# A fused graph and expert kernel: centred key and query weights, old scores first, tiles 2 and 3 apart

## The diff under test

- The mean is no longer taken off the rows before keys and queries are made. GpSimd makes the matrix I - 1/128 early, TensorE multiplies it into the key and query weights in the middle of the first graph layer, ScalarE copies the product back, and the plain rows of x2 are turned. `rows_normed` (the features) and the 0.5 terms move behind the combining.
- Keys and queries alternate between two banks; the order of all engines is rearranged so that `keys_queries` and `features_back` come earlier.
- The logits of the first expert layer get their bias in ScalarE's copy, and a matmul with a summing matrix in place of a transpose adds their two parts, so VectorE's two additions go. ScalarE loads its table for the exponential before the logits are there.
- The last group of four experts of tile 3 is computed and combined in two pieces of two (`last_experts`).
- Ten score blocks in place of seven, listed in `ATTEND` (source tile, bank, target tiles from, to), those that need no tile-3 keys first; products with features start as soon as a block's exponential is there.
- The diagonal matrices and their four matmuls go; VectorE instead adds the row's own place to the transposed mask (four operations in the first expert layer).
- Tiles 0 and 1 still end as a pair; tiles 2 and 3 end each alone, and the first hidden product by halves takes the turning of tiles 2 and 3 between its parts.

```diff
@@ -89,6 +90,11 @@
 LG_BANKS = [3, 4]
 LG_BACK = [2, 4]
 TILE_BANK = [4, 0, 2, 0]
+LAST_BANK = 3
+KQ_BANK = [5, 4]
+PV2_BANK = [0, 0, 1, 6]
+ATTEND = [(0, 2, 0, 2), (1, 2, 0, 2), (2, 5, 0, 3), (0, 3, 2, 3), (1, 3, 2, 3), (3, 7, 0, 3),
+          (0, 2, 3, 4), (1, 3, 3, 4), (2, 5, 3, 4), (3, 4, 3, 4)]
...
-        diag = xbo
+        centre = xf[:, 0, :]
...
@@ -470,12 +491,12 @@
             pool.wait_ge(S["ld_rows"], 16)
             for n in range(T):
                 nc.gpsimd.tensor_tensor(v_sb[:, n, :], v_sb[:, n, :], r_("bv"), ALU.add).then_inc(S["v_biased"], 1)
+            nc.gpsimd.tensor_scalar(centre, ident, 1.0 / D, 0.0, ALU.subtract, ALU.add).then_inc(S["centre_made"], 1)
...
             for c in range(WD_CHUNKS, 16):
                 split(c)
             power("ln2b")
-            pool.wait_ge(S["lone_made"], 1)
-            pool.wait_ge(S["x1_made"], 2)
-            for t in range(T):
-                last = nc.gpsimd.tensor_tensor(diag[:, t, :], ident, lone[:, t:t + 1].to_broadcast([P, P]), ALU.mult)
-            last.then_inc(S["diag_made"], 1)
+            pool.wait_ge(S["ln2"], 4)
             for c in range(16, 21):
                 split(c)
             power("f0")
-            for c in range(21, N_CHUNKS):
-                split(c)
+            split(21)
+            split(22)
             power("f1")
             norms(0)
+            split(23)
             norms(1)
+            norms(2)
             power("f2")
-            norms(2)
             power("f3")
             norms(3)
             power("ln4a")
             power("ln4b")
+            power("ln4c")
...
@@ -593,7 +611,8 @@
             def logits_copy(hf):
                 act.wait_ge(S["lg0_mm"], hf + 1)
-                nc.scalar.copy(lgT[:, half_cols(hf)], ps[0:2 * E, LG_BANKS[hf], front]).then_inc(S["lg0_copied"], 1)
+                nc.scalar.activation(lgT[:, half_cols(hf)], ps[0:2 * E, LG_BANKS[hf], front], ACT.Identity,
+                                     bias=l_("bg0")[0:2 * E, :]).then_inc(S["lg0_copied"], 1)
...
@@ -640,6 +659,8 @@
                     outputs_copy(0, 1)
                 if k == 6:
                     attended_copy(0)
+                    act.wait_ge(S["wkq_mm"], 1)
+                    nc.scalar.copy(l_("wkq"), ps[:, 7, 2 * P:4 * P]).then_inc(S["wkq_made"], 1)
...
@@ -676,7 +697,10 @@
                 hidden_first(1, c)
             high_part(22)
             high_part(23)
-            logits_copy(1)
+            act.wait_ge(S["h0_act"], 2 * KT)
+            act.wait_ge(S["warmed"], 2)
+            nc.scalar.activation(warm[:, :], warm[:, :], ACT.Exp).then_inc(S["warmed"], 1)
+
             def features_copy(t):
                 act.wait_ge(S["f_tr"], t + 1)
                 nc.scalar.copy(xT[:, tok(t)], ps[:, 7, 0:P]).then_inc(S["f_copied"], 1)
@@ -684,52 +708,62 @@
             def lengths(t):
                 act.wait_ge(S["kq_mm"], t + 1)
+                bank = KQ_BANK[t % 2]
                 for i in range(2):
-                    last = nc.scalar.activation(squares[:, 2 * t + i, :], ps[:, 5, i * D:(i + 1) * D], ACT.Square,
+                    last = nc.scalar.activation(squares[:, 2 * t + i, :], ps[:, bank, i * D:(i + 1) * D], ACT.Square,
                                                 accum_out=ss[:, t, i:i + 1])
                 last.then_inc(S["kq_ss"], 1)
-                nc.scalar.copy(kqT[:, 1, tok(t)], ps[:, 5, 2 * D:3 * D]).then_inc(S["q_copied"], 1)
+
+            def queries_copy(t):
+                act.wait_ge(S["kq_mm"], t + 1)
+                nc.scalar.copy(kqT[:, 1, tok(t)], ps[:, KQ_BANK[t % 2], 2 * D:3 * D]).then_inc(S["q_copied"], 1)
             def keys_normed(t):
                 act.wait_ge(S["kq_root"], t + 1)
...
-            def attend(i, j, bank, cols):
-                act.wait_ge(S["at2_mm"], i + 1)
-                nc.scalar.activation(prob2[:, j, cols], ps[:, bank, cols], ACT.Exp, scale=rs[:, j, 1:2])\
-                    .then_inc(S["exp2"], 1)
+            def attend(i):
+
+                j, bank, a, b = ATTEND[i]
+                act.wait_ge(S["at2_mm"], {0: 2, 3: 5}.get(i, i + 1))
+                act.wait_ge(S["kq_root"], j + 1)
+                nc.scalar.activation(prob2[:, j, a * P:b * P], ps[:, bank, attended_cols(i)], ACT.Exp,
+                                     scale=rs[:, j, 1:2]).then_inc(S["exp2"], 1)
             features_copy(0)
             lengths(0)
+            queries_copy(0)
+            logits_copy(1)
+            features_copy(1)
             logits_function(1)
-            features_copy(1)
             keys_normed(0)
             lengths(1)
+            queries_copy(1)
             keys_copy(0)
             keys_normed(1)
+            keys_copy(1)
             features_copy(2)
-            keys_copy(1)
             lengths(2)
+            queries_copy(2)
+            attend(0)
+            features_copy(3)
+            attend(1)
             keys_normed(2)
+            lengths(3)
             keys_copy(2)
-            t = T - 1
-            features_copy(t)
-            attend(0, 0, 2, old)
-            attend(1, 1, 3, old)
-            lengths(t)
-            attend(2, 2, 4, old)
-            keys_normed(t)
-            keys_copy(t)
-            attend(3, t, 7, slice(0, N))
-            for j in range(t):
-                attend(4 + j, j, 2 + j, new)
-            act.wait_ge(S["warmed"], 2)
+            queries_copy(3)
+            keys_normed(3)
+            attend(2)
+            attend(3)
+            keys_copy(3)
+            for i in range(4, len(ATTEND)):
+                attend(i)
+            act.wait_ge(S["warmed"], 3)
             nc.scalar.activation(warm[:, :], warm[:, :], ACT.Gelu).then_inc(S["warmed"], 1)
             for i in range(2):
...
-            nc.vector.tensor_scalar(lone[:, :], mx[:, :, 0, 0], LEAST_MAX, None, ALU.is_lt).then_inc(S["lone_made"], 1)
+            then(nc.vector.tensor_scalar(lone[:, :], mx[:, :, 0, 0], LEAST_MAX, -MASKED, ALU.is_lt, ALU.mult))
...
                 hidden_low(0, c)
             normalise(1, 0)
             normalise(1, 1)
-
-            def logits_top(x_, bias, x_lo, tiles=range(T)):
-
+            dve.wait_ge(S["sb_mm"], STEPS * 2)
+            for t in range(T):
+                nc.vector.scalar_tensor_tensor(out=maskT[:, t, tok(t)], in0=identb[:, :], scalar=lone[:, t:t + 1],
+                                               in1=maskT[:, t, tok(t)], op0=ALU.mult, op1=ALU.add)\
+                    .then_inc(S["own_made"], 1)
+
+            def logits_top(lg, tiles=range(T)):
...
                 tiles, some = range(2 * hf, 2 * hf + 2), tiles_of(hf)
                 dve.wait_ge(S["lg0_tr"], hf + 1)
-                lg = ps[:, LG_BACK[hf], 0:4 * E].rearrange("p (t e) -> p t e", t=2)
-                logits_top(lg[:, :, 0:E], r_("bg0"), lg[:, :, E:2 * E], tiles)
-                nc.vector.tensor_tensor(prob[:, some, :], logit[:, some, :], top[:, some, 0:1].to_broadcast([P, 2, E]),
+                lg = first_lg(hf)
+                logits_top(lg, tiles)
+                nc.vector.tensor_tensor(prob[:, some, :], lg, top[:, some, 0:1].to_broadcast([P, 2, E]),
                                         ALU.subtract).then_inc(S["lg0_shift"], 1)
+
+            def first_tops(hf):
+                top_numbers(first_lg(hf), range(2 * hf, 2 * hf + 2))
...
+            def add_expert(t, half, i):
+
+                bank, e = TILE_BANK[t] + half, half * EH + i
+                if t == T - 1 and e >= E - 2:
+                    bank, i = LAST_BANK, i - 2
+                return nc.vector.scalar_tensor_tensor(
+                    out=x2[:, t, :], in0=ps[:, bank, i * D:(i + 1) * D], scalar=gate[:, t, e:e + 1],
+                    in1=(x1 if e == 0 else x2)[:, t, :], op0=ALU.mult, op1=ALU.add)
+
             def combine(t, half):
                 dve.wait_ge(S["gm2"], 2 * t + half + 1)
-                for e in range(half * EH, (half + 1) * EH):
-                    ins = nc.vector.scalar_tensor_tensor(
-                        out=x2[:, t, :], in0=ps[:, TILE_BANK[t] + half, (e % EH) * D:(e % EH + 1) * D],
-                        scalar=gate[:, t, e:e + 1], in1=(x1 if e == 0 else x2)[:, t, :],
-                        op0=ALU.mult, op1=ALU.add)
-                    if e % EH < EH - 1:
+                for i in range(EH):
+                    if t == T - 1 and half and i == EH // 2:
+                        dve.wait_ge(S["gm2"], 2 * T + 1)
+                    ins = add_expert(t, half, i)
+                    if i < EH - 1:
                         then(ins)
                 ins.then_inc(S["combined"], 1)
                 dve.wait_ge(S["combined"], 2 * t + half + 1)
...
-            def rows_centred(t):
+            def rows_normed(t):
...
+                nc.vector.scalar_tensor_tensor(out=xf[:, t, :], in0=f_sb[:, t, 0:D], scalar=0.5,
+                                               in1=x2[:, t, :], op0=ALU.mult, op1=ALU.add).then_inc(S["fs_made"], 1)
+
+            def rows_statistics(t):
```

(252 more changed lines are left out.)

133 lines of the change are left out of this document (76 added, 57 removed).

## The computation

```python
x = x + _L0_gnn_ref(_layernorm(x), ..., adj, ...)      # 8 heads, masked softmax
x = x + _L0_ffn_ref(_layernorm(x))                     # H = gelu(x W1 + b1); the best of 8 experts by H Wg + bg, y = p (H Wd[e] + bd[e])
x = x + _L1_gnn_ref(_layernorm(x), adj, Wq, Wk)
x = x + _L1_ffn_ref(_layernorm(x))                     # the two best of 8 experts, each gelu(x W1 + b1) W2 + b2
...
def _L1_gnn_ref(features, adj, Wq, Wk):
    Qn = _cos_normalize(features @ Wq.T)               # rows over their length, at least 1e-4
    Kn = _cos_normalize(features @ Wk.T)
    att = jnp.where(adj > 0, Kn @ Qn.T, NEG)
    att = jax.nn.softmax(att, axis=1)
    prop_fea = att @ features
    adj_mask = (jnp.sum(adj, axis=1) > 0).astype(features.dtype)[:, None]
    prop_fea = adj_mask * prop_fea + (1.0 - adj_mask) * features
    return 0.5 * prop_fea + 0.5 * features
```

## The kernel as it stood

| | us |
|---|---|
| median of 3 runs | 166.1 (164.79 to 167.44) |
| profiled execution | 165.4, span 163.6 |
| PE busy | 148.7 (91%) |
| DVE busy | 116.7 (71%) |
| ACT busy | 94.8 (58%) |
| POOL busy | 85.9 (53%) |

### Profiler output for the unedited kernel

The page is one execution under the profiler, slowest core; times in us unless marked ns, Lnnn a source line. Parts: engine busy times, 40 slices in busy tenths (PEclk is TensorE's granted clock), DMA queues, the critical chain, the costliest instruction groups (busy, mean ns, idle before and its releaser), DMA issues.

```text
span 163.6 us, 2613 instructions
## 1 busy us (share of the span) xinstructions
PE 148.7 (91%) x841; PEld 108.6 (66%) x842; DVE 116.7 (71%) x334; ACT 94.8 (58%) x185; POOL 85.9 (53%) x121
## 2 busy tenths in 40 slices
PE   7897998999986999989996778989999999999971
PEld 2255675565864688767775356948788888888871
DVE  3778997784852345699939911373999699998994
ACT  3367588266785845472153444715894976876800
POOL 8879999659999999995902222120000033123020
PEclk9999999999999999999999999999999999999999
DMA  5996758993009280000000000000000000000002
GB/s 182 336 254 164 168 170 304 271 305 130 2 2 283 105 303 18 0 0 4 2 0 0 0 0 0 4 0 0 0 0 0 2 6 0 0 0 0 0 4 64
DMA packets 6925, 12.61 MB, mean 77 GB/s; under 512 B 1088, under 2 KB 1984, under 8 KB 6848
## 3 DMA queue, kind: packets, MB, share of 16 engines
q1 hardware_dynamic: 6224, 11.86, 23.9%
q0 software_dynamic: 288, 0.30, 0.8%
q10 hardware_dynamic: 400, 0.30, 0.6%
HBM read 10.22 MB, written 0.26 MB: 64 GB/s over the span
## 4 chain that ended last, share of the span: by engine, by line
PE 55%; DVE 12%; POOL 11%; DMA 8%; SPq 6%; ACT 3%; issue 3%; DVEq 0%; POOLq 0%
PE ps L1175 52%; DMA w_raw<-in_chunks 7%; SPq L312 5%; DVE x L990 3%; POOL w_lo L430 2%; DVE x L1138 2%; POOL w_lo L431 2%; DMA x_sb<-in_x 2%; POOL root L418 2%; POOL w_hi L426 1%; POOL bd_st L485 1%; ACT part L589 1%; DVE xn L821 1%; DVE stats L803 1%; SPq L300 1%
## 5 line engine op out<-in xcount | busy, mean ns | idle before, releaser
L447 POOL TENSOR_TENSOR o_sb<-o_sb,part 128x512 f32<-128x512 f32 x5 | 6.9, 1381 | 40.8 <-DVE part L1124 34.7
L853 DVE CUSTOM_DVE_ANT_0 ps<-ps,mask 128x512 f32<-128x512 f32 x32 | 22.0, 704 | 5.6 <-PE ps L1175 5.4
L757 ACT ACTIVATE big<-ps,early_sb 128x512 f32<-128x512 f32 x32 | 20.8, 685 | 8.8 <-PE ps L1175 8.8
L568 ACT ACTIVATE big<-ps 128x1024 f32<-128x1024 f32 x16 | 16.4, 1027 | 5.9 <-PE ps L1175 5.6
L1175 PE MATMUL ps<-q_st,k_st 128*128 128x256 f32 x64 | 18.4, 374 | 0.0
L1175 PE MATMUL ps<-k_st,q_st 96*128 96x512 f32 x32 | 13.9, 455 | 1.2 <-DVE mx L853 0.9
L1175 PE MATMUL ps<-maskT,identb 128*128 128x512 bf16 (+2 forms) x38 | 14.1, 372 | 0.4 <-ACT big L700 0.4
L1087 DVE TENSOR_TENSOR h_lo<-big,h_hi 128x512 fp32r<-128x512 f32 x16 | 12.6, 811 | 1.1 <-ACT h_hi L765 0.8
L1175 PE MATMUL ps<-w_hi,h_hi 128*128 128x512 f32 x32 | 13.2, 412 | 0.0
L1175 PEld LDWEIGHTS ps<-q_st,k_st 128*128 128x128 f32 x64 | 12.5, 195 | 0.8
L1087 DVE TENSOR_TENSOR w_hi<-big,w_hi 128x512 fp32r<-128x512 f32 x16 | 12.4, 810 | 0.5 <-ACT w_hi L765 0.3
(11 more groups left out here) (253 smaller groups left out, 400.6 us busy)
## 6 DMA issues: line engine op xcount, KB each, us to landing
w_raw<-in_chunks SPq DMA_DIRECT2D x12, 256.0 KB, 7.2
adj_sb<-in_adj SPq DMA_DIRECT2D x4, 256.0 KB, 4.7
k_raw<-in_chunks SPq DMA_DIRECT2D x4, 256.0 KB, 3.1
big<-in_chunks SPq DMA_DIRECT2D x4, 256.0 KB, 3.2
late_sb<-in_late SPq DMA_DIRECT2D x1, 984.0 KB, 9.9
sel<-late_sb SPq DMA_DIRECT2D x1, 512.0 KB, 8.9
q_raw<-in_chunks SPq DMA_DIRECT2D x2, 256.0 KB, 4.3
early_sb<-in_early SPq DMA_DIRECT2D x1, 387.0 KB, 3.3
```

The costliest lines, as they stand in the source:

```text
L447: nc.gpsimd.tensor_tensor(acc[:, :], acc[:, :], part[:, e % 2, :], ALU.add).then_inc(S["acc_made"], 1)
L568: nc.scalar.activation(big[:, 2 * h:2 * h + 2, :], ps[:, b:b + 2, :], ACT.Exp, scale=DH ** -0.5)\
L757: nc.scalar.activation(whole[:, c, :], ps[:, (c + 1) % 4, :], ACT.Gelu, bias=e_("fb1", i, E * KT)).then_inc(S["h_act"], 1)
L853: nc.vector.tensor_tensor_reduce(out=ps[:, n % 2, :], in0=ps[:, n % 2, :], in1=mask[:, t, :], scale=1.0, scalar=-3e38, op0=ALU.add, op1=AL ...
```

## Forecast, written ahead of the run

The prediction took a chain of small dependent steps alternating between engines to set the seam's end, not TensorE's total. Its terms, 4 + 2 + 0.3 - 0.8, gave about 5.5 us, so 160.6 us, between 158.0 and 163.8.

## Timing with the edit

The kernel now needs 3.2% less time.

| | before | after |
|---|---|---|
| median | 166.77 us (164.79 to 167.93, 4 executions) | 158.77 us (158.62 to 159.02, 4 executions) |
| profiled execution, span | 165.4 us, 163.6 us | 158.62 us, 156.8 us |
| ratio after to before | | 0.968, 95% interval 0.963 to 0.973 |

What follows compares the result with a forecast made beforehand.

Steps and rivals of the forecast that it cites:

- The gates of tiles 2 and 3 come earlier, 4 us: First expert layer: without logit additions, centring and table load in the path, combining of tiles 2 and 3 ends near 89.4, not 93.4.
- TensorE can follow: Expert groups of tiles 2 and 3: TensorE keeps up, no longer waiting 1.49 us for tile 0's keys before tile 1's.
- The attention gets 2 us: Last combining to last product: 2 us off from earlier copying of tile 3, earlier scores and exponentials, and no own-feature products.
- The seam to the hidden product stays or gives 0.5 us: The 3.6 us from 106.3 to 109.94 stay: tiles 0 and 1 start earlier, VectorE has more small steps; gain 0 to 0.5 us.
- The first graph layer and the mask additions cost 0.5 to 1 us: Centring product and its copy in the first graph layer, plus VectorE's mask additions, together lose 0.5 to 1 us.
- Behind the seam everything arrives nearly whole: Second expert layer: it fills TensorE to the end, so what the seam gains should reach the end nearly whole.
- The granted clock may fall with fewer idle matmuls: Seam: more TensorE waits could lower the clock, adding about 8 us, ending near 168 us; slower by over 2% given 0.04.

## Afterwards

### Why the prediction was right on the time and wrong in its parts

The forecast was 160.6 us, between 158.0 and 163.8; measured was 158.77 us, inside the range, with a ratio to the kernel before of 0.968 (0.963 to 0.973). The main cause of the gain is the seam between the first expert layer and the second graph layer: tile 3's rows are turned and projected directly behind their combining, in place of behind the keys of tile 2. With that order put back alone the changed kernel took 161.97 us, 160.74 in the one execution at the upper clock (a mean granted clock of 0.995 or more, where 1 is 2.4 GHz), against 158.46 to 159.39 in seven such executions with it. The second cause stands at the very end: two small VectorE additions moved away from the last weighing gave 1.0 us by themselves in the kernel before (162.15 to 162.28 us against 163.19 to 163.31 in its fastest four).

- **The gates of tiles 2 and 3 come earlier, 4 us: wrong cause, and too large.** The profiled executions before and after do differ by 3.5 us when tile 3 is combined. But 1.6 us of difference was there at 49 us, mostly since a weight piece landed late in the trace of the kernel before. From the start of tile 2's expert products to tile 3's combining 20.08 us became 17.41, so the term measured 2.7 us. The combining of tile 2 did start near the forecast 83.0 (at 82.55), but "TensorE can follow" failed: VectorE then waited 1.24 us for TensorE ahead of the last two experts. The table load of 1.28 us, which the prediction took out of the path, was worth nothing: without the early load the kernel took 158.74 us, and that wait of VectorE was 0.2 us shorter. What had held the exponential back before was ScalarE's list, where the squared lengths of tile 0 stood ahead of it until 83.5 us.
- **The attention gets 2 us: right in mechanism, slightly small.** From tile 3's combining to the last product with features 12.86 us became 10.12, 2.7 us less: 2.5 us of them up to tile 3's turned keys, and 0.2 us behind them. The own-feature products, which the prediction counted among the causes, do cost 0.6 us in the seam (9.0 us to the first results with them back, 8.4 without), yet the kernel with them back took 158.91 us, as its tile 3 was combined 0.5 us earlier. What the more numerous score blocks do by themselves was not tried.
- **The seam to the hidden product stays or gives 0.5 us: wrong sign.** From the last product with features to the router products 6.53 us became 6.98, 0.45 us more. The first half starts earlier against the last product (3.3 us behind it in place of 3.7), but VectorE then ends tile 3, splits tiles 0 and 1, and normalises tiles 2 and 3 in one list, and TensorE waits for the second half.
- **The first graph layer and the mask additions cost 0.5 to 1 us: too small.** The centring product (0.60 us on TensorE) and its copy (0.38 us on ScalarE) delayed the first normalising by at most 0.6 us: its inverse root starts at 47.59, against 46.96 in the trace of the kernel before with only the bias rows moved, whose weight piece was early, and 47.23 with the centring undone. A further 0.8 us is lost up to tile 2's expert products, which start 24.97 us behind that root in place of 24.17. Neither the centring undone (24.95) nor GpSimd's two new waits taken out (25.06) gave that back; with the mask additions out and the diagonal matrices back it was 24.56, and of that 0.4 us the traces put only 0.1 us beside the mask additions. The rest is not isolated. Together the two losses are 1.4 us. The centring still pays for itself: without it tile 3 was turned 1.3 us later and the kernel took 159.41 us, 0.5 to 0.8 us more by the fastest times and the traces, an amount that the medians do not resolve.
- **Behind the seam everything arrives nearly whole: a step left out.** The prediction called the second expert layer full on TensorE and left out the moved bias rows. The trace of the kernel before had the evidence: two 128x128 additions took 1.66 us in place of the 0.61 us that they take where they were moved to, and TensorE stood idle for 0.93 us until the weighing behind them was done. The span from the router products to the end shrank by 1.06 us (50.79 to 49.73).
- **The granted clock may fall with fewer idle matmuls: the opposite way.** The kernel before is the one whose clock falls: in 16 of 37 executions on three chips its mean was 0.985 to 0.990. In the trace of the kernel before with only the bias rows moved TensorE had been idle from 91 to 92 us and nearly so to 93, and the granted clock then was 0.52 for 3.5 us. Fourteen idle matmuls there in place of six kept it up in all twelve executions and took the median from 164.73 to 163.64 us. Of eight executions of the changed kernel one fell (0.989, 161.86 us).

By the traces the change gives 4.5 us without the late piece: 1.2 up to tile 3's combining (91.2 us in the kernel before with only the bias rows moved, whose piece was early, 90.0 in the changed kernel; 2.7 gained and 1.4 lost), 2.7 in the attention, 0.45 lost at the hidden product, and 1.1 at the end. The times agree: fastest against fastest, 163.05 to 163.63 us before, on three chips, and 158.46 to 158.62 after, the change gives 4.6 us, or 5.2 on the one of these chips on which both ran. (The first chip's kernel before was never faster than 164.79 in four executions.) Undone one by one, the end is worth 1.0 us, tile 3's order about 2.2 us, and the centring 0.5 to 0.8. The remaining 0.6 to 0.9 us is not isolated. The gone wait of TensorE (1.49 us, ahead of tile 1's keys) and the last group in two pieces are candidates; neither was tried alone. What the medians show beyond that goes with late weight pieces and the lower clock in executions of the kernel before: with 14 idle matmuls in the kernel before, the profiled execution, with a late piece and a clock of 1.0, took 165.04 us against 163.06 of the fastest. In seven traces of the changed kernel and its variants the piece was there by 33.03 us, in the kernel before and its variants anywhere from 31.1 to 34.5. Whether the changed kernel is less prone to a late piece is not shown by so few; a longer late load, as it has, made no difference to the kernel before (ratio 1.000, 0.995 to 1.006).

So the time was near by luck in part: 4 us were credited to gates that gave 2.7, and 0.8 us to losses that were 1.4, while the end, the lower clock and the late piece, which the sum did not have, made up for it.

### What to carry to other kernels

Look for the last item that passes through a chain of engines (here tile 3) and ask, for every list it stands in, what stands ahead of it that it does not need: moving it there was worth more (about 2.2 us) than any piece of removed work that was put back alone (0.5 to 0.8 us for the centring, nothing for the own-feature products with the mask additions or for the table load). One trace of the kernel before can hold a late transfer; before a difference between two traces is credited to a change, compare them at a point which the change does not touch. Read the last microseconds too: a two-operand VectorE addition beside a GpSimd one can hold up what everyone waits for.

### What the hardware showed that was not expected

**The granted clock in short waits.** In the kernel before with only the bias rows moved TensorE had 0.33 us of work in 2 us, and the clock was then at its lower level, 1.2 GHz, for 3.5 us; in the changed kernel with tile 3's keys put back it had 0.11 us of work in 2 us, and the clock was low for about 6 us.

The Trainium skill, "TensorE: Matmul & The Clock Gate", section "What's actually happening", describes a hardware block that sets the clock by how busy the engine has been recently. The traces agree, as each fall stands behind such a stretch. The same wait does not always bring the fall: in the first trace of the kernel before TensorE had 0.24 us of work from 93 to 95 us and kept a clock of 1.00.

**VectorE beside GpSimd.** Two normalising operations took 1.44 us beside GpSimd's subtractions and 0.60 us alone; two additions with all operands in SBUF took 1.66 us beside GpSimd's addition and 0.61 us alone; and the four mask additions of 128x128, in bf16, took 760 ns each beside GpSimd's splits:

```profile
58.09 3.04 DVE L972 SCALAR_TENSOR_TENSOR maskT<-identb,lone,maskT 128x128 bf16<-128x128 bf16 x4
```

The Trainium skill, "SBUF — State Buffer", section "SBUF: two separate sides", describes a port pair that these two engines share and that the one which starts first keeps for its whole instruction. The 1.66 us fit that: the first addition began 0.2 us before GpSimd's, and the second could end only behind it, at 156.7 us, GpSimd's at 156.56. A wait that keeps GpSimd off for 0.8 us was free here: without the two waits the kernel took 158.79 us, with them 158.77 and 159.07.
